# Two attention layers: the second block of a group handled five tiles later, and the last block finished in two halves

## What was changed

In the first four segments the second block of a group has its rows added at tile 18 in place of 13, its shift at 21 in place of 16 and its scores at 28 in place of 23; the first block's scores move from tile 17 to 15. In ScalarE's loop over the chunks the second block is normalised at chunk 15 of the group in place of 12, and its factors are made at chunk 2 of the next group (for the last group in the loop, at the last chunk) in place of 15; the first block's factors move from chunk 13 to 12, and the store of the turned r factors from chunk 2 to 4. TensorE's turn of the r factors stays at tile 30. In the last segment the lag grows from 16 to 20 tiles, and the second block is accumulated in two halves of 256 columns, of which the second, in a bank of its own, runs its last 16 tiles behind the first half's. The halves are copied, projected, put through elu, summed, normalised and stored one after the other, each with its own statistics.

```diff
--- before.py
+++ after.py
@@ -67,7 +67,9 @@
     LAST = SEGMENTS - 1
     ALL = 2 * BLOCKS
 
-    LAG = 16
+
+    LAG = 20
+    HALF_LAG = 16
 
     BY_DMA = (8, 10, 12, 14, 16, 18, 20, 22, 24, 26, 28, 29, 30, 31)
     TO_TURN = 4
@@ -343,18 +345,25 @@
         for i in range(TILES):
             LAST_ORDER.append((i, 0))
             while len([1 for _, b in LAST_ORDER if b == 1]) < (i + 1) * (TILES - LAG) // TILES:
-                LAST_ORDER.append((len([1 for _, b in LAST_ORDER if b == 1]), 1))
-        LAST_ORDER += [(i, 1) for i in range(TILES - LAG, TILES)]
+                jt = len([1 for _, b in LAST_ORDER if b == 1])
+                LAST_ORDER += [(jt, 1), (jt, 2)]
+        for i in range(TILES - LAG, TILES - HALF_LAG):
+            LAST_ORDER += [(i, 1), (i, 2)]
+        LAST_ORDER += [(i, h) for h in (1, 2) for i in range(TILES - HALF_LAG, TILES)]
+
+        def done_piece(jt, b):
+
+            return LAST * TILES + LAST_ORDER.index((jt, b)) + 1
 
         def done_with(n):
 
             seg, jt = divmod(n, TILES)
-            return n + 1 if seg < LAST else LAST * TILES + LAST_ORDER.index((jt, 1)) + 1
+            return n + 1 if seg < LAST else done_piece(jt, 2)
 
         def done_block(e):
 
             seg, b = divmod(e, 2)
-            return (seg + 1) * TILES if seg < LAST else LAST * TILES + LAST_ORDER.index((TILES - 1, b)) + 1
+            return (seg + 1) * TILES if seg < LAST else done_piece(TILES - 1, b)
 
         block = ctx.enter_context(nc.Block())
 
@@ -442,10 +451,10 @@
             sp.wait_ge(r_stored[0], 16)
             sp.wait_ge(r_stored[1], 16 * GROUPS)
             sp.wait_ge(last_normed, 1)
-            sp.dma_start(out_v[BLOCKS - 1][:, D:K * D], flat(rows1[1][:, 1:K, :])).then_inc(last_stored, 16)
+            sp.dma_start(out_v[BLOCKS - 1][:, 3 * D:K * D], rows1[1][:, 3, :]).then_inc(last_stored, 16)
             sp.wait_ge(out_stored[0], 16 * (BLOCKS // 2))
             sp.wait_ge(out_stored[1], 16 * (BLOCKS // 2 - 1))
-            sp.wait_ge(last_stored, 16 * 2)
+            sp.wait_ge(last_stored, 16 * 3)
 
         @block.gpsimd
         def _(pool):
@@ -552,7 +561,10 @@
                 pool.wait_ge(last_relu_made, h + 1)
                 piece = relu_pos[1][:, h * BLOCK // 2:(h + 1) * BLOCK // 2]
                 G.tensor_tensor(piece, piece, flat(rows1[1][:, 2 * h:2 * h + 2, :]), ALU.add).then_inc(last_added, 1)
-            make_rstd(ALL - 1)
+                cols = slice(2 * h, 2 * h + 2)
+                pool.wait_ge(moments_made, ALL + h)
+                pool.wait_ge(normed_made, ALL - 1)
+                G.tensor_tensor(rstd[:, cols], variance[:, cols], half_neg[:, cols], ALU.pow).then_inc(rstd_made, 1)
 
         @block.scalar
         def _(act):
@@ -748,7 +760,7 @@
                     keep_w1_t()
                 if n == 14:
                     load_r(1)
-                if g >= 2 and at == 2:
+                if g >= 2 and at == 4:
                     store_r1(g - 2)
                 if g >= 1:
                     if at == 3:
@@ -760,15 +772,16 @@
                     if at == 9:
                         normalise(2 * g - 2)
                     if at == 12:
-                        normalise(2 * g - 1)
-                    if at == 13:
                         make_factors(2 * g - 2)
                         if 2 * g >= X_BLOCKS:
                             load_resid(2 * g)
                     if at == 15:
-                        make_factors(2 * g - 1)
-                        if 2 * g >= X_BLOCKS:
-                            load_resid(2 * g + 1)
+                        normalise(2 * g - 1)
+                if (g >= 2 and at == 2) or n == CHUNKS - 1:
+                    done = g - 1 if n < CHUNKS - 1 else g
+                    make_factors(2 * done - 1)
+                    if 2 * done >= X_BLOCKS:
+                        load_resid(2 * done + 1)
             for b in range(BLOCKS - 2):
                 make_values1(b)
             store_r1(GROUPS - 2)
@@ -824,23 +837,37 @@
                 normalise(e)
 
 
-            act.wait_ge(products_done, done_block(ALL - 1))
             act.wait_ge(agg_turned, ALL - 1)
-            for h in range(2):
-                piece = slice(h * BLOCK // 2, (h + 1) * BLOCK // 2)
-                A.activation(agg[:, piece], acc[LAST % 2][1][:, piece], ACT.Copy).then_inc(last_kept, 1)
-            act.wait_ge(y_made, BLOCKS - 2)
-            for h in range(2):
+
+            def keep_half(h):
+                act.wait_ge(products_done, done_piece(TILES - 1, 1 + h))
+                A.activation(agg[:, h * BLOCK // 2:(h + 1) * BLOCK // 2], (acc[LAST % 2][1], turned[0])[h][:, 0:BLOCK // 2],
+                             ACT.Copy).then_inc(last_kept, 1)
+
+            def elu_half(h):
                 act.wait_ge(last_num_made, h + 1)
                 for func, to, made in ((ACT.Relu, relu_pos[1], last_relu_made), (ACT.Exp, elu_exp[1], last_exp_made)):
                     for s in (2 * h, 2 * h + 1):
                         ins = A.activation(to[:, s * D:(s + 1) * D], raw[1][:, s * D:(s + 1) * D], func, scale=recip[:, s:s + 1])
                     ins.then_inc(made, 1)
+
+            keep_half(0)
+            act.wait_ge(y_made, BLOCKS - 2)
+            elu_half(0)
+            keep_half(1)
             act.wait_ge(shift_n_made, ALL)
-            A.activation(rows1[1][:, 0, :], rows1[1][:, 0, :], ACT.Identity, bias=shift_n[:, 0:1],
-                         scale=rstd[:, 0:1]).then_inc(normed_made, 1)
+            for s in range(2):
+                ins = A.activation(rows1[1][:, s, :], rows1[1][:, s, :], ACT.Identity, bias=shift_n[:, s:s + 1],
+                                   scale=rstd[:, s:s + 1])
+            ins.then_inc(normed_made, 1)
             act.wait_ge(normed_made, ALL)
-            act.dma_start(out_v[BLOCKS - 1][:, 0:D], rows1[1][:, 0, :]).then_inc(last_stored, 16)
+            act.dma_start(out_v[BLOCKS - 1][:, 0:2 * D], flat(rows1[1][:, 0:2, :])).then_inc(last_stored, 16)
+            elu_half(1)
+            act.wait_ge(shift_n_made, ALL + 1)
+            A.activation(rows1[1][:, 2, :], rows1[1][:, 2, :], ACT.Identity, bias=shift_n[:, 2:3],
+                         scale=rstd[:, 2:3]).then_inc(normed_made, 1)
+            act.wait_ge(normed_made, ALL + 1)
+            act.dma_start(out_v[BLOCKS - 1][:, 2 * D:3 * D], rows1[1][:, 2, :]).then_inc(last_stored, 16)
 
         @block.vector
         def _(dve):
@@ -1033,23 +1060,23 @@
...
@@ -1127,7 +1154,7 @@
                         keep_mean()
                     if seg == 1 and jt == 5:
                         part_bound1()
-                    for b, (add_at, shift_at, score_at) in enumerate(((7, 10, 17), (13, 16, 23))):
+                    for b, (add_at, shift_at, score_at) in enumerate(((7, 10, 15), (18, 21, 28))):
                         e = 2 * seg - 2 + b
                         if jt == add_at:
                             add_rows(e)
@@ -1169,6 +1196,7 @@
             dve.wait_ge(relu_pos_made, BLOCKS - 1)
             for h in range(2):
                 cols = slice(2 * h, 2 * h + 2)
+                piece = slice(h * BLOCK // 2, (h + 1) * BLOCK // 2)
                 got = misc[h][:, 0:2 * PW].rearrange("p (s c) -> p s c", c=PW)
                 dve.wait_ge(last_projected, h + 1)
                 V.tensor_scalar(empty[:, cols], got[:, :, D], 0.0, None, ALU.is_equal).then_inc(empty_made, 1)
@@ -1188,13 +1214,11 @@
                 dve.wait_ge(last_y_made, h + 1)
                 for s in (2 * h, 2 * h + 1):
                     ins = V.bn_stats(stats[:, s, :], rows1[1][:, s, :])
-            ins.then_inc(stats_made, 1)
-            moments_of_stats(ALL - 1)
-            shift_rows(ALL - 1)
-            dve.wait_ge(shift_n_made, ALL)
-            for s in range(1, K):
-                ins = V.tensor_scalar(rows1[1][:, s, :], rows1[1][:, s, :], rstd[:, s:s + 1], shift_n[:, s:s + 1], ALU.mult, ALU.add)
-            ins.then_inc(last_normed, 1)
+                ins.then_inc(stats_made, 1)
+                moments_of_stats(ALL - 1 + h, cols)
+                shift_rows(ALL - 1 + h, cols)
+            dve.wait_ge(shift_n_made, ALL + 1)
+            V.tensor_scalar(rows1[1][:, 3, :], rows1[1][:, 3, :], rstd[:, 3:4], shift_n[:, 3:4], ALU.mult, ALU.add).then_inc(last_normed, 1)
 
         @block.tensor
         def _(pe):
@@ -1310,6 +1334,25 @@
                     ins = mm(acc[seg % 2][b][:, :], values[:, jt, :], place_of(n)[:, b * BLOCK:(b + 1) * BLOCK],
                              start=jt == 0, stop=jt == TILES - 1)
                 ins.then_inc(products_done, 1)
+
+            def last_products(jt, b):
+                n = LAST * TILES + jt
+                if jt == 0:
+                    pe.wait_ge(agg_kept, 2 * (LAST - 1) - 1 + min(b, 1))
+                if jt == 0 and b == 2:
+                    pe.wait_ge(mask_stored, CHUNKS - 2 * len(BY_DMA))
+                pe.wait_ge(weights_ready, n + 1)
```

(50 more changed lines are left out.)

## What the kernel has to compute

```python
# two graph attention layers on the same 4096 x 4096 0/1 matrix adj; N = 4096, D = 128
h0 = inlayer2 @ W0.T + b0
e0 = leaky_relu((h0 @ w1 + b1)[:, None] + (h0 @ w2 + b2)[None, :], 0.01)
x = layernorm(x + softmax(e0 where adj > 0) @ x)
h1 = x @ W1
e1 = leaky_relu((h1 @ a[:128])[:, None] + (h1 @ a[128:])[None, :], 0.2)
x = layernorm(x + elu(softmax(e1 where adj > 0) @ h1))
```

## Where the time went without the edit

| | |
|---|---|
| median of three runs | 502.04 us |
| the profiled execution | 503.79 us, span 502.0 us |
| TensorE matmul busy | 486.2 us, 97% |
| VectorE, ScalarE, GpSimd busy | 429.8, 229.6, 136.2 us |
| TensorE busy from 58 to 228 us | 170.0 of 170.0 us |
| TensorE busy from 228 to 243 us | 14.42 of 15.0 us |
| TensorE busy from 490 to 502 us | 1.61 of 12.0 us |

### Profiler output for the unedited kernel

The page is one execution under the profiler, slowest core; times in us unless marked ns, Lnnn a source line. Parts: engine busy times, 40 slices in busy tenths (PEclk is TensorE's granted clock), DMA queues, the critical chain, the costliest instruction groups (busy, mean ns, idle before and its releaser), DMA issues.

```text
span 502.0 us, 4770 instructions
## 1 busy us (share of the span) xinstructions
PE 486.2 (97%) x1335; PEld 231.4 (46%) x1335; DVE 429.8 (86%) x870; ACT 229.6 (46%) x404; POOL 136.2 (27%) x107
## 2 busy tenths in 40 slices
PE   8899999999999999999999999999999999999991
PEld 6545544444444444443444444444444444444440
DVE  5779899899968998699988998899979999799434
ACT  3777686668776786765652221113102300113132
POOL 1189995115101330013203460022101220031111
PEclk9999999999999999999999999999999999999996
DMA  8999999999999999999630000101110001001100
GB/s 301 385 356 390 349 293 359 376 330 342 330 339 378 348 349 259 355 376 351 198 117 1 21 22 0 43 1 42 42 42 1 29 14 42 1 1 42 42 22 22
DMA packets 73129, 91.72 MB, mean 183 GB/s; under 512 B 32585, under 2 KB 33166, under 8 KB 73102
## 3 DMA queue, kind: packets, MB, share of 16 engines
q1 hardware_dynamic: 69232, 84.10, 52.0%
q10 hardware_dynamic: 3870, 7.31, 4.1%
HBM read 79.83 MB, written 4.23 MB: 167 GB/s over the span
## 4 chain that ended last, share of the span: by engine, by line
PE 91%; DVE 6%; issue 1%; POOL 1%; ACT 0%; POOLq 0%; DVEq 0%; ACTq 0%
PE acc L1310 81%; PE turned L1227 3%; DVE weights L964 2%; DVE weights L960 2%; PE misc L1341 1%; PE acc L1292 1%; PE turned L1233 1%; PE misc L1329 1%; DVE agg L1061 0%; DVE rows L1006 0%; DVE rows L998 0%; PE acc L1250 0%; PE acc L1210 0%; DVE stats L1032 0%; PE acc L1216 0%
## 5 line engine op out<-in xcount | busy, mean ns | idle before, releaser
L1310 PE MATMUL acc<-weights,values 128*128 128x512 f32 x736 | 327.1, 593 | 1.5 <-DVE weights L964 0.9
L1310 PEld LDWEIGHTS acc<-weights,values 128*128 128x128 f32 x736 | 135.3, 190 | 156.5 <-issue 144.8
L964 DVE SCALAR_TENSOR_TENSOR weights<-r_rows,factor_t,mask_t 128x1024 f32<-128x1024 f32 x108 | 146.0, 1382 | 19.8 <-PE acc L1310 16.3
L1310 PE MATMUL acc<-mask_t,values 128*128 128x512 f32 x272 | 119.0, 592 | 0.0
L960 DVE SCALAR_TENSOR_TENSOR weights<-r_rows,factor_t,mask_t 128x1024 f32<-128x1024 f32 x76 | 94.2, 1278 | 8.2 <-PE acc L1310 7.0
L1310 PEld LDWEIGHTS acc<-mask_t,values 128*128 128x128 f32 x272 | 51.4, 190 | 63.1 <-issue 59.5
L597 ACT ACTIVATE mask<-adj_in 128x1024 fp8e4<-128x1024 int32 x72 | 72.1, 1049 | 7.9 <-PE acc L1310 7.1
L503 POOL TENSOR_TENSOR rstd<-variance,half_neg 128x4 f32<-128x4 f32 x16 | 28.8, 1801 | 165.0 <-DVE variance L1048 131.4
L591 ACT ACTIVATE mask_t<-adj_in 128x1024 fp8e4<-128x1024 int32 x48 | 52.4, 1138 | 13.1 <-PE acc L1310 11.1
L960 DVE SCALAR_TENSOR_TENSOR mask_t<-r_rows,factor_t,mask_t 128x1024 f32<-128x1024 f32 x36 | 46.4, 1330 | 1.7 <-PE acc L1310 1.7
L683 ACT ACTIVATE adj_in<-adj_in,shift_n,rstd 128x128 f32<-128x128 f32 x28 | 11.5, 482 | 74.0 <-DVE shift_n L1052 74.0
(11 more groups left out here) (166 smaller groups left out, 263.3 us busy)
## 6 DMA issues: line engine op xcount, KB each, us to landing
adj_in<-in_adj_dram SPq DMA_DIRECT2D x128, 512.0 KB, 6.3
mask_t<-in_L_gnn_inlayer_dram SPq DMA_DIRECT2D x8, 256.0 KB, 4.5
r_rows<-r_dram ACTq DMA_DIRECT2D x4, 512.0 KB, 6.4
x_dram<-rows ACTq DMA_DIRECT2D x8, 256.0 KB, 4.7
adj_in<-x_dram SPq DMA_DIRECT2D x8, 256.0 KB, 2.6
out_dram<-adj_in ACTq DMA_DIRECT2D x7, 256.0 KB, 2.0
mask_t<-in_x_dram SPq DMA_DIRECT2D x3, 512.0 KB, 6.5
values<-x_dram SPq DMA_DIRECT2D x6, 256.0 KB, 4.2
```

The costliest lines, as they stand in the source:

```text
L964: V.scalar_tensor_tensor(place_of(n), r_rows[:, seg % 2, :], factor_t[layer][:, jt:jt + 1], mask_bytes(g, q, k, 0, GROUP), ALU.max, ALU.mu ...
L1310: ins = mm(acc[seg % 2][b][:, :], values[:, jt, :], place_of(n)[:, b * BLOCK:(b + 1) * BLOCK], start=jt == 0, stop=jt == TILES - 1)
```

## Measured

The edit cost 2.4% of the run time.

The changed kernel takes 514.14 us (median of four runs, 512.89 to 515.72); the kernel before, in the same rounds, 501.73 us. The ratio is 1.0235, with a 95% interval of 1.0197 to 1.0272: slower by about 12.4 us, well above the range that was forecast. The profiled execution took 512.89 us, its span is 511.1 us.

A forecast was written before the change was run, and what follows sets the result against it. TensorE was taken to bound the kernel, busy without a gap from 58 to 228 us and 243 to 490 us. The sum was 502.0 + 3.7 + 0.1, less a little for the removed wait: 505.6 us, range 503.0 to 507.6.

The forecast's parts named there:

- the new places of rows and scores: Between TensorE's busy stretches: moving rows and scores may only keep or remove its one 0.54 us wait for VectorE.
- The rival reading: TensorE's tile 19, normalising-earlier run: scores and rows too close; each wait stays above 1.2 us, time above 511.5 us.
- The wait at the turn of the r factors: Tile 30, second and third segments: factors come behind ScalarE's mask, TensorE waits nearly 2 us each, about +3.7 us.
- The tail: Around the last product's end: about +0.5 us and a few tenths ahead, some 0.8 us saved behind; about even.

## Looking back

### Why the prediction missed by 8.5 us

The forecast was 505.6 us, 503.0 to 507.6, most likely slower; measured were 514.14 us against 501.73. The side was right. The size was wrong, above all because one thing was put at nothing.

**The step that failed** was that the new places of rows and scores could do no more to TensorE than keep or remove one wait of 0.54 us. They are the main cause of the loss. The first block's scores moved from tile 17 to 15, and VectorE got there before ScalarE had normalised the block: it stood 2.45 us in each of three segments. Then came the scores (1.8 us), three tiles of weights and, at tile 18, the second block's rows (4.3 us), and the weights of tile 19 were late: TensorE waited 1.96, 1.96 and 2.50 us, 6.42 us in all. With nothing changed but the first block's normalising one chunk earlier on ScalarE, these waits fell to 0, 0 and 0.30 us and the kernel took 505.91 us in place of 514.14. The rival reading, that scores and rows stand too close on VectorE whatever they wait for, falls with that run. Whether the wait in front of the scores would cost as much without the rows close behind it was not tried. The forecast gave the move no price, and did not ask where ScalarE stood when the scores' turn came. The timeline of the kernel before, second segment, the same normalising on ScalarE (L683) and the scores on VectorE (L1061):

```profile
110.41 1.65 ACT L683 ACTIVATE rows<-rows,shift_n,rstd 128x128 f32<-128x128 f32 x4
...
115.45 0.28 DVE L1061 SCALAR_TENSOR_TENSOR agg<-rows,u_rows 128x128 f32<-128x128 f32 x1
```

The normalising ended at 112.06 us and the scores began at 115.45: 3.4 us of slack. The changed kernel's execution ran 1.9 us ahead here, and with that taken off its normalising ended at the same place (110.16 us in both). But VectorE was free for the scores at 107.74, which is 5.8 us earlier (115.45 less 1.9, less 107.74): two tiles were taken off, and the second block's rows no longer stand ahead. 5.8 less 3.4 us is 2.4, the wait of 2.45 us.

The Trainium skill (PSUM — Partial Sum Buffer, Engine vs sequencer instructions) says that the queues of ScalarE, VectorE and GpSimd are strictly first in, first out. The trace of the changed kernel agrees: the next weights started at 112.02 us, right behind the scores, though nothing in them depends on the scores.

**The wait at the turn of the r factors was right** in place and near in size: forecast nearly 2 us in two segments, 3.7 us in all; measured 1.58 and 2.42, 4.0 us. It came from the order foreseen, ScalarE's mask ahead of the factors: with only the factors put ahead of the mask both waits were gone, and the kernel took 511.84 us. That the sum came so near is in part luck: some 0.8 us of the 2.42 probably belongs to the next cause, and with the first block's normalising one chunk earlier both waits were 1.57 us.

**Not foreseen at all** was a wait through GpSimd: the second block's rows come five tiles later, so its reciprocal root on GpSimd does too, and so do the sums of the first block, which stand behind it in GpSimd's program; ScalarE's next load of residual rows waits for those sums, and in the third segment it stood 7.4 us. This put the masks and the second block's normalising off, and TensorE lost 0.82 us; the wait at the turn of the r factors, 0.84 us longer in that segment than in the one before, probably goes with it. With the normalising earlier the stand is 5.1 us, the loss 0.67 and the wait at the turn 1.57 us in both segments. This path was read from the traces and not changed by itself.

**The tail was mis-sized a little.** Forecast: half a microsecond and some tenths lost in front of the last product's end, 0.8 saved behind it, about even. Measured: 0.60 lost, 1.17 saved. With the last block's halves alone, and all else as before, the kernel took 501.58 us, ratio 0.999, which is no difference that the times can show.

With the first block's normalising one chunk earlier, the factors ahead of the mask and everything else of the change kept, the kernel took 502.99 us, ratio 1.0001 to the kernel before: the two causes are the loss.

One part stays open. From the first turn of the aggregates on the traces differ by 11.0 us (11.57 lost, 0.57 gained), the medians by 12.4. In its three other runs the changed kernel had a mean granted clock of 0.984 to 0.987, against 0.994 in the profiled run, which was also the fastest; a fall of the clock behind a wait, as another run showed it, would fit. So would a longer head: in the six traces of all kernels the stretch ahead of the first turn of the aggregates took either 87.2 to 87.3 us, as in the changed kernel's, or 89.2 to 89.4. No trace of those three runs is there to tell.

### What to carry to other kernels

When work on an in-order engine is moved earlier, ask first where its producer on the other engine stands at the new place, and only then how long the work is: two tiles of advance, with other work close behind, cost 6.4 us here because the producer's place was not moved with it. When a job moves to a later step of an engine's loop, look at what it lands behind in that step, and put the job that another engine waits for first. An engine that waits 0.54 us between 60 and 490 us has hardly anything to win from spreading the work that feeds it.

### What was not expected of the hardware

TensorE's clock fell to half in one profiled execution, the one with the factors ahead of the mask: after a pause of 2.51 us the granted clock was 0.50 from 248 to 250 us, which is 1.2 in place of 2.4 GHz, 0.69 in the mean of the next two, and full again from 252 us. It cost 1.7 us on top of the pause. In the changed kernel's profile a pause of 2.50 us at the same tile was followed by a full clock (1.00 from 250 to 252 us). A wait of this length may so cost more than itself, in some executions and not in others. The Trainium skill (TensorE: Matmul & The Clock Gate, HAM oscillation — how this bites in real kernels) describes idle gaps that put the clock to half so that the next work starts slow; the first execution agrees, with such a start behind 2.51 us, and the second shows that a gap of 2.50 us need not bring it.
